# Projections of values moved one pair's period later in a fused attention and mixture-of-experts kernel

### What is the reference?

```
x = x + tanh(g_xattn) * xattn(layernorm(x), ctx, ctx)
x = x + tanh(g_ffn) * ffn(layernorm(x))

xattn: H, DK, DV, MEM = 16, 64, 64, 128; x and ctx are (8, 256, 128) float32
  q = queries @ wq + bq;  k = concat(ctx @ wk + bk, mk);  v = concat(ctx @ wv + bv, mv)
  scores = q k^T / sqrt(DK);  attn = softmax(scores);  out = attn v
  return out @ wo + bo
ffn: 8 experts of width 176, the two best of each token, and a shared expert of width 352
  logits = x @ gate_w.T;  combine = normalised top-2 of softmax(logits) * 2.5
  g = silu(x @ w_gate) * (x @ w_up);  y = sum over e of combine * (g @ w_down)
  return y + (silu(x @ sw_gate) * (x @ sw_up)) @ sw_down
```

### What was edited?

The projections of values and their copies to SBUF stand one whole period later in the turns of TensorE and VectorE. The places of their own for V 0 (ahead of the third score product, and ahead of the third maximum) are dropped. V 0 then stands behind the last maximum's product of pair 0, where V 1 stood; V 31 stands in period 30, after the third transposed scores of pair 30 and before the transposed maxima of pair 31, where no V stood. Nothing is added to or left out of the work, and no wait is changed.

```diff
 PE_TURN = {...
-           "Q": [(1, -1.26)], "K": [(1, -1.08)], "V": [(1, -1.32)],
+           "Q": [(1, -1.26)], "K": [(1, -1.08)], "V": [(1, -0.32)],
            "M": [(1, -0.82), (1, -0.8), (1, -0.45), (1, -0.43)], "N": [(1, -0.27)],
...
 DVE_TURN = {...
-            "u": [(8 * NBLK, -3.9)], "x": [(8, -1.98)], "Q": [(1, -1.14)], "K": [(1, -0.93)], "V": [(1, -1.24)],
+            "u": [(8 * NBLK, -3.9)], "x": [(8, -1.98)], "Q": [(1, -1.14)], "K": [(1, -0.93)], "V": [(1, -0.24)],
             "M": [(1, -0.8), (1, -0.7), (1, -0.44), (1, -0.34)],
...
-FIRST_PE = {("b", 0): -4.6, ("c", 0): -4.5, ("x", 0): -4.4, ("w", 0): -4.3, ("w", 1): -4.2, ("Q", 0): -1.2, ("K", 0): -1.1,
-            ("V", 0): -0.6}
+FIRST_PE = {("b", 0): -4.6, ("c", 0): -4.5, ("x", 0): -4.4, ("w", 0): -4.3, ("w", 1): -4.2, ("Q", 0): -1.2, ("K", 0): -1.1}
...
-FIRST_DVE = {("s", 0): -4.9, ("u", 0): -4.8, ("n", 0): -4.7, ("c", 0): -4.5, ("x", 0): -4.4, ("w", 0): -4.3, ("w", 1): -4.2,
-             ("V", 0): -0.57}
+FIRST_DVE = {("s", 0): -4.9, ("u", 0): -4.8, ("n", 0): -4.7, ("c", 0): -4.5, ("x", 0): -4.4, ("w", 0): -4.3, ("w", 1): -4.2}
```

### Where does the old version spend its time?

How to read it: one execution, slowest core, us unless ns; L and a number is a source line. 1 busy time by engine, 2 the same in 40 slices (tenths; PEclk the granted TensorE clock), 3 DMA queues, 4 the chain that set the end, 5 groups by cost and what they waited for, 6 DMA issues and landing times.

```text
span 515.9 us, 9237 instructions
## 1 busy us (share of the span) xinstructions
PE 484.8 (94%) x3447; PEld 347.0 (67%) x3447; DVE 347.1 (67%) x620; ACT 289.1 (56%) x419; POOL 345.4 (67%) x275
## 2 busy tenths in 40 slices
PE   1699999999999999999999999999899889999997
PEld 0566766667666666766666676666568667877885
DVE  3865668557557766666876566676876886669663
ACT  3364556555673556567355656644775654565553
POOL 4443657794598499659749965943769685946663
PEclk9999999999999999999999999999999999999999
DMA  8600000500510240060024006402704200000000
GB/s 292 162 1 1 3 1 8 75 1 1 68 16 1 30 54 1 1 80 3 3 31 53 1 1 80 143 1 38 121 0 54 29 0 22 0 22 0 1 21 22
DMA packets 19516, 18.65 MB, mean 36 GB/s; under 512 B 3224, under 2 KB 14608, under 8 KB 19472
## 3 DMA queue, kind: packets, MB, share of 16 engines
q1 hardware_dynamic: 18272, 15.95, 18.1%
q10 hardware_dynamic: 1200, 2.12, 1.1%
HBM read 8.62 MB, written 1.05 MB: 19 GB/s over the span
## 4 chain that ended last, share of the span: by engine, by line
PE 79%; issue 5%; POOL 5%; DVE 4%; DMA 3%; ACT 2%; SPq 1%; DVEq 0%; POOLq 0%; ACTq 0%
PE double L651 11%; PE bank_o L579 10%; PE double L488 8%; PE double L556 8%; PE double L516 6%; PE bank_o L572 6%; PE bank_o L672 5%; PE double L501 5%; PE double L542 5%; PE double L546 4%; PE bank_o L613 3%; PE bank_s L600 3%; POOL qk L1300 2%; PE double L527 2%; DMA r_bc<-recip 2%
## 5 line engine op out<-in xcount | busy, mean ns | idle before, releaser
L989 DVE TENSOR_REDUCE nmax<-double 128x2 fp32r<-128x768 f32 x128 | 116.6, 954 | 63.5 <-PE double L516 63.5
L810 ACT ACTIVATE probs<-double 128x1024 f32<-128x1024 f32 x96 | 96.0, 1026 | 41.3 <-PE double L556 31.1
L1251 POOL TENSOR_TENSOR psum_keys<-probs 128x1024 f32<-128x1024 f32 x30 | 71.6, 2388 | 39.0 <-ACT probs L810 22.7
L1255 POOL TENSOR_TENSOR psum_keys<-psum_keys,probs 128x1024 f32<-128x1024 f32 x30 | 71.9, 2396 | 23.9 <-ACT probs L810 21.0
L1300 POOL TENSOR_TENSOR qk<-ffn_work,qk 128x512 fp32r<-128x512 f32 x42 | 54.5, 1298 | 29.4 <-ACT qk L877 29.2
L1261 POOL TENSOR_TENSOR o_raw<-o_raw,r_bc 128x512 f32<-128x512 f32 x32 | 41.3, 1303 | 40.5 <-DMA r_bc<-recip 35.1
L579 PE MATMUL bank_o<-probs,v_sb 128*64 128x256 f32 x512 | 60.7, 379 | 0.0
L817 ACT ACTIVATE o_raw<-bank_o 128x512 f32<-128x512 f32 x32 | 19.1, 598 | 73.5 <-PE bank_o L579 73.5
L579 PEld LDWEIGHTS bank_o<-probs,v_sb 128*64 128x64 f32 x512 | 36.8, 137 | 32.1 <-issue 14.0
L556 PEld LDWEIGHTS double<-qk 64*128 64x128 f32 x768 | 54.7, 185 | 4.1
L556 PE MATMUL double<-qk 64*128 64x256 f32 x768 | 56.0, 277 | 0.0
(11 more groups left out here) (178 smaller groups left out, 882.4 us busy)
## 6 DMA issues: line engine op xcount, KB each, us to landing
r_bc<-recip SPq DMA_DIRECT2D x64, 128.0 KB, 3.8
x_tok<-in_x SPq DMA_DIRECT2D x4, 256.0 KB, 6.7
ffn_work<-in_ctx SPq DMA_DIRECT2D x4, 256.0 KB, 9.2
out<-ffn_work SPq DMA_DIRECT2D x3, 256.0 KB, 2.3
ffn_work<-in_L_ffn_w_gate SPq DMA_DIRECT2D x1, 704.0 KB, 6.0
ffn_work<-in_L_ffn_w_up SPq DMA_DIRECT2D x1, 704.0 KB, 6.4
bv_room<-in_L_ffn_w_down SPq DMA_DIRECT2D x8, 88.0 KB, 3.2
probs<-in_L_xattn_wq_w ACTq DMA_DIRECT2D x1, 512.0 KB, 4.2
```

The costliest lines, as they stand in the source:

```text
L810: nc.scalar.activation(probs[:, gp % PSLOT, j, :, :], double_of("S", n)[:, :, :], ACT.Exp).then_inc(att["exped"], 1)
L989: nc.vector.tensor_reduce(nmax[:, gp % 2, c:c + DK + 1:DK], double_of("M", n)[:, :, 0:T], axis=AX.X, op=ALU.max, negate=True).then_inc(att ...
L1251: nc.gpsimd.tensor_tensor(total, at[:, 0], at[:, 1], ALU.add).then_inc(att["summed1"], 1)
L1255: nc.gpsimd.tensor_tensor(total, total, at[:, 2], ALU.add).then_inc(att["summed"], 1)
```

### What were the times without the change?

| what | value |
| --- | --- |
| time, median of 3 runs | 518.06 us (517.33 to 519.63) |
| profiled execution, its own time | 518.03 us |
| its span in the profile | 515.9 us |
| PE busy | 484.8 us (94%) |
| VectorE (DVE) busy | 347.1 us (67%) |
| ScalarE (ACT) busy | 289.1 us (56%) |
| GpSimd (POOL) busy | 345.4 us (67%) |
| chain that ended last | PE 79%, issue 5%, POOL 5%, DVE 4%, DMA 3%, ACT 2% |
| granted TensorE clock, mean | 0.998 |

### What did the forecast say?

TensorE was taken to bound the attention periods, with only the two ends counting: 518.06 - 0.5 (start) + 0.8 (end) = 518.4 us, no change. It predicted 518.3 us, range 517.2 to 519.4.

### What happened to the run time?

About level: a run takes 0.29% more time than it did.

The changed kernel takes 520.85 us (median of 21 runs, 519.63 to 523.43); the kernel before took 519.50 us in the 21 runs beside them (517.33 to 521.89). The ratio is 1.0029, 95% interval 1.0017 to 1.0041: slower by 0.29%, about 1.5 us, where a change of about 0.05% had been forecast. The forecast was added up from 518.06 us, the median of the first three runs of the kernel before; its 21 runs have a median 1.44 us higher, so of the 2.55 us between the forecast of 518.3 us and the 520.85 us measured only about 1.1 us are a miss on the effect of the change.

What follows compares the result with a forecast made beforehand.

Steps and rivals of the forecast that it cites:

- half a microsecond earlier, and V 0 costs nothing behind it: Pair 0: without V 0's copy, transposed maxima and all behind come about 0.5 us earlier; V 0 runs free during the last maxima.
- the term of -0.5 us: Start of the kernel, pair 0: the transposed maxima and everything behind them come about 0.5 us earlier.
- the split of the gate weights waits for V 31, and all moves by 0.8 us: Before pair 31: ScalarE's split waits for V 31; split, exponential, shift copy and scores come about 0.8 us later, and this stays.
- The rival that the prediction priced at 521 us: V 31's bank still held by the maxima, late split delaying second weight split and down weights; slower by over 0.5%: chance 0.08.
- the forecast of +0.3 us: Whole kernel: the start's - 0.5 us and the end's + 0.8 us together, called no change.
- no difference in the steady periods: Between first and last attention periods: only the number of the V in each slot changes, so no time difference expected.

### Why was the prediction wrong?

**The main cause: TensorE's clock fell to half behind two gaps that the change opened or widened, and took back the gain that should have offset a longer wait.** With products that nobody reads put into both gaps the changed kernel took 519.27 us, ratio to before 0.9998 (0.9979 to 1.0017), against 520.85 us and 1.0029 without them, and the longer wait at the end was left as it was (5.19 us, with the change 5.17, before 4.17). So some 1.6 us, give or take 0.7, hang on the gaps' being empty. The mean granted clock over the timed runs agrees for these three: 0.994 before, 0.991 with the change, 0.996 with the gaps filled.

The wait is not free for all that. With V 0 and V 1 back at their old places the clock stayed at 1.00 in the profile, the wait at the end was that of the change, and the kernel took 520.59 us, as slow as the change. With the split of the gate weights moved behind the exponential the wait was gone, the start stayed at half the clock, and the kernel took 518.42 us. Filling the gaps and moving the split each take the whole loss away, the second because it shortens the stretch at the end below its length of before (2.87 against 4.17 us); neither shows the other part to be nothing. An estimate of the shares: among the runs of one kernel the time falls by about 0.33 us for each 0.001 that the mean clock rises (all 151 runs with a clock on record, each against the mean of its kernel). Put to the same clock of 0.994 by this, the change takes 519.9 us and the kernel with filled gaps 520.0, so clock explains their difference; before takes 519.1 and 519.6 in its two sets of runs, V 0 and V 1 at the old places 521.0, the split moved 518.0, each give or take 0.2 to 0.4. About 1 us of the measured 1.5 us is then clock, and the rest is what the waits leave.

**The start: "half a microsecond earlier, and V 0 costs nothing behind it".** The first half was right: without the copy of V 0 between the maxima the transposed maxima came 0.59 us earlier, counted from the first score products (4.16 against 4.75 us). The step that failed is that all behind them comes earlier too; the term of -0.5 us measured +0.41 us. V 0 had kept TensorE at work between the score products; without it the engine stood idle 0.94 and 0.42 us there (before: 0.44 and 0.16 us around V 0 and V 1), and the granted clock was then 0.50 at 24 to 26 us, the lower of its two levels. V 0 took 1.52 us in place of 0.95 us, the queries of pair 1 1.59 us in place of 0.91 us, and the first transposed scores stood at 7.00 us in place of 6.59 us. Eight kernels were profiled, once each: before, the change, and six variants of the change. In all four with that gap empty the clock fell there and the stretch took 7.00 to 7.80 us; in all four with products in it (V 0 or others) the clock stayed at 1.00, and with products that need no copy the stretch took 6.04 and 6.06 us. That is the half microsecond of the forecast, to be had only with the clock. Page "TensorE: Matmul & The Clock Gate" of the Trainium skill, Part 1 on the clock gate, says that the clock is throttled unless activity releases it; the trace agrees, with 0.50 behind the emptied gap and 1.00 behind the filled one.

**The end: "the split of the gate weights waits for V 31, and all moves by 0.8 us".** The split is a ScalarE task that overwrites what V 31 reads and stands ahead of the exponential that TensorE waits for. The mechanism was right and the size nearly so. The split started at 365.07 us, when V 31 had ended, and the stretch from the third scores of pair 30 to the first of pair 31 grew from 4.17 to 5.17 us, by 1.00 us. With the split moved behind the exponential and the copy of the shift that stretch took 2.87 us. V 31 does run in an idle TensorE for nothing (the transposed maxima of pair 31 begin 1.66 us behind the third scores of pair 30 with it and without it); what it costs is ScalarE's turn. The rival that the prediction priced at 521 us, V 31 finding its bank held and the late split holding up the weights behind it, did not happen: V 31 began at 363.98 us, as the third scores ended, and with the same wait and a full clock the way from the first scores of pair 31 to the feed-forward part took 11.38 us, before 11.40 us. That the measured time lies near 521 us is chance.

**What was left out at the end: half the clock behind the longer gap.** The idle time before those scores is 2.60 us, where it was 1.60 us. In the profile of the change the clock was then 0.50 at 370 to 372 us, and the way to the feed-forward part took 12.90 us in place of 11.40 us. It does not come each time: of three profiles with 2.60 us of empty gap, each of another kernel, two show half the clock behind it and one does not; of the three with a shorter gap (0.27 to 1.60 us) and the two with it filled none does. In how many of the timed runs it came is not known. The same page of the Trainium skill says, in the same part, of the rise of the clock at the start of a kernel that its point differs from run to run. Here it is a fall in the middle of a kernel that differs, and there are no two profiles of one kernel to show it. The runs of the kernel before, from 517.33 us at a mean clock of 1.000 to 522.51 us at 0.989, are in keeping with it.

**The sum.** The base of the forecast, 518.06 us, was 1.44 us too low, the chance of its three runs as far as is known. Waits alone give -0.54 + 1.00 = +0.46 us (the start with its gap filled, and the end), near the forecast of +0.3 us. The measured +1.5 us needs about 1 us more, and slow clock gives that: at the start the way from 6.05 us (gap filled) to 7.00 us is 0.95 us, and behind the end it is 1.5 us when it happens. Both in full would be more than was measured, so the second cannot cost its full 1.5 us beyond before in each run.

**The middle: "no difference in the steady periods".** From the transposed maxima of pair 1 to those of pair 31 there are 330.09 us before and 330.67 us in the profile of the change, and from 330.12 to 330.71 us in four kernels of the same order there (the split moved, both gaps filled, and each gap filled alone). Most of the difference lies in one period: from the maxima of pair 8 to those of pair 9 it takes 10.72 or 10.73 us in three profiles, before and the two with the start filled, and 11.14 to 11.22 us in the other five, where TensorE stands idle 0.47 to 0.49 us for the keys of pair 9. In those five, GpSimd had waited 1.48 to 1.56 us for a transfer of reciprocals some 15 us earlier, in the three 0.76 to 0.83 us. Whether the change makes that transfer late or it is chance stays open with one profile of each; if the filled start keeps it early, up to 0.5 us of what the fill gives back is this and not the clock.

**What stays open besides** is how the clock's part divides between the two gaps. With the start alone filled the kernel took 520.16 us and with the end alone 520.49 us, and their intervals overlap with each other and with that of the change.

### What carries over to other kernels?

A small task between two dependent products can be worth its time as work that keeps the matrix engine's clock up: the stretch with V 0 in it took 6.59 us, without it 7.00 us; before moving it away, read the granted clock in short stretches behind each gap that the move opens, and price the work behind the gap at both levels. A task moved into an idle slot also moves whatever waits for its last instance: look through the turns of the other engines for a task that waits for it and stands ahead of work on the path, and move that one too. Here the move of one turn on ScalarE was worth about 2 us (518.42 against 520.85 us), more than the whole effect of the change.

### What was not expected of the hardware?

Two short idle times, 0.94 to 1.02 us and 0.18 to 0.42 us with two products' 0.44 to 0.69 us between them, came with half the clock in four profiles of four; in one of them, that with the split moved, the clock was already 0.50 from 22 us on, ahead of the second idle time. In sum TensorE was idle no longer in that stretch than before (1.37 against 1.39 us), where the clock stayed at 1.00. Six products of 512 columns took 1.49 us at the lower level and 0.86 us at the higher. Nine products of 512 columns whose result is thrown away, 2.30 us of work, made the kernel no slower where they filled a wait (520.49 us with them alone, 520.85 us without).
